# Expert stage of a fused attention and product-key kernel: scatter pieces issued one ahead of the up chunks, and low part 7 in front of product 8

### What does this kernel compute?

```python
fs, pk = jax.lax.top_k(all_sc, K)
fi = jnp.take_along_axis(all_idx, pk, axis=-1)      # 8 heads x 8 of 4096 experts a token
wd = expert_down[fi]
wu = expert_up[fi]
hidden = jax.nn.gelu(jnp.einsum('btd,bthkd->bthk', xn, wd), approximate=False)
hidden = hidden * jax.nn.relu(fs)
return jnp.einsum('bthk,bthkd->btd', hidden, wu)
```

### Which lines change?

In the first half of a block each scatter piece is issued one group of up chunks sooner: pieces 0 and 1 come before the first group, and piece 8 before the last group of tile 1 of the block before. Both halves are written as one loop; in the second half the order stays piece 9 + n, then group n. On VectorE the low part of piece 7 moves from behind the product of piece 8 to in front of it.

```diff
                     for n in range(NP):
+                        if n == 8:
+                            low(i, 7, first)
                         times_c(i, n)
                         if n in steps:
                             steps[n]()
-                        if n > 0:
+                        if n > 0 and n != 8:
                             low(i, n - 1, first)
                         if n == 9 and not first:
                             finish(i - 1, 1, isinstance(i, int) and i == 1)
...
-                    for n in range(8):
-                        c_piece(i, n, first)
-                        if not first:
+                    c_piece(i, 0, first)
+                    for n in range(NP):
+                        if n < NP - 1:
+                            c_piece(i, n + 1, first)
+                        if n >= 8:
+                            up(i, 0, 4 * (n - 8), 4, first)
+                        elif not first:
                             up(i - 1, 1, 4 * n, 4, second)
-
-                    c_piece(i, 8, first)
-                    for n in range(8):
-                        if n < 7:
-                            c_piece(i, 9 + n, first)
-                        up(i, 0, 4 * n, 4, first)
```

### What did one profiled run look like?

One profiled execution on the slowest core, in us unless ns is written; L12 is line 12 of the kernel. 1 busy time (PEld: TensorE's weight loads), 2 busy tenths in 40 slices (PEclk: granted clock), 3 DMA queues, 4 the chain that ended last, 5 costly groups with the idle time before them and its releaser, 6 DMA issues. The chain is left out here.

```text
span 1824.1 us, 45887 instructions
## 1 busy us (share of the span) xinstructions
PE 1683.6 (92%) x16962; PEld 1406.6 (77%) x16962; DVE 1543.7 (85%) x4710; ACT 837.2 (46%) x2030; POOL 128.3 (7%) x240
## 2 busy tenths in 40 slices
PE   6999999999999999999947599999999999999999
PEld 5667777677776677776736588898888888898888
DVE  5598888988888988888986788888898888888895
ACT  2655545555455545455516244444444334444442
POOL 1000001100011100011009000000000000000000
PEclk9999999999999999999968699999999999999999
DMA  5011110001110011100500000000000000000000
GB/s 189 12 32 39 39 37 30 19 31 39 37 39 25 18 37 39 37 30 19 217 22 16 7 17 24 8 19 22 22 22 22 22 16 22 10 18 22 22 22 12
DMA packets 47253, 60.41 MB, mean 33 GB/s; under 512 B 5744, under 2 KB 38512, under 8 KB 46704
## 3 DMA queue, kind: packets, MB, share of 16 engines
q1 hardware_dynamic: 47216, 59.92, 10.1%
HBM read 43.98 MB, written 15.93 MB: 33 GB/s over the span
## 5 line engine op out<-in xcount | busy, mean ns | idle before, releaser
L297 PE MATMUL ups<-upw_h,tok_l 128*128 128x256 f16 x1024 | 280.1, 273 | 29.8 <-DVE tok_l L1493 29.8
L1361 ACT ACTIVATE tok_h<-early 128x512 f16<-128x512 f32 x256 | 161.2, 630 | 315.3 <-DVE early L1485 315.3
L298 PE MATMUL ups<-upw_l,tok_h 128*128 128x256 f16 x1024 | 279.8, 273 | 0.0
L299 PE MATMUL ups<-upw_h,tok_h 128*128 128x256 f16 x1024 | 279.7, 273 | 0.0
L298 PE MATMUL dps<-zb,wd_h 128*128 128x256 f16 x1024 | 279.1, 273 | 0.0
L297 PE MATMUL dps<-zb,wd_l 128*128 128x256 f16 x1024 | 279.1, 273 | 0.0
L299 PE MATMUL dps<-zb,wd_h 128*128 128x256 f16 x1024 | 279.1, 273 | 0.0
L1485 DVE SCALAR_TENSOR_TENSOR early<-cps,g_s,early 128x512 f32<-128x512 f32 x256 | 191.1, 747 | 91.7 <-ACT early L1350 49.0
L1350 ACT ACTIVATE early<-dps,undo_d 128x512 f32<-128x512 f32 x256 | 176.0, 687 | 179.7 <-PE dps L299 178.4
L519 ACT ACTIVATE prob<-sim,negmax 128x144 f32<-128x144 f32 x512 | 188.4, 387 | 121.4 <-DVE negmax L805 121.4
L1493 DVE TENSOR_TENSOR tok_l<-early,tok_h 128x512 f16<-128x512 f32 x256 | 174.6, 682 | 1.6
(11 more groups left out here) (215 smaller groups left out, 3792.4 us busy)
## 6 DMA issues: line engine op xcount, KB each, us to landing
xin<-in_L_attn_x SPq DMA_DIRECT2D x17, 256.0 KB, 3.4
z_scratch<-zhl SPq DMA_DIRECT2D x16, 256.0 KB, 2.0
share<-in_L_ffn_expert_down SPq DMA_DIRECT2D x16, 256.0 KB, 2.6
share<-in_L_ffn_expert_up SPq DMA_DIRECT2D x16, 256.0 KB, 2.8
xres<-in_L_attn_x SPq DMA_DIRECT2D x16, 256.0 KB, 2.7
out<-y SPq DMA_DIRECT2D x32, 128.0 KB, 1.7
early<-in_L_ffn_expert_down SPq DMA_DIRECT2D x1, 4096.0 KB, 12.9
rows<-in_L_ffn_expert_up SPq DMA_DIRECT2D x1, 4096.0 KB, 22.3
```

The costliest lines, as they stand in the source:

```text
L297: pe.matmul(outp, wl, xh, start=first, stop=False)
L298: pe.matmul(outp, wh, xl, start=False, stop=False)
L299: return pe.matmul(outp, wh, xh, start=False, stop=last)
L1361: act.activation(tok_piece(tok_h, n), tok_piece(g, n), ACT.Copy).then_inc(tok_hi, 1)
```

### How fast was the old version?

| | |
|---|---|
| median of 3 runs | 1825.97 us (1825.71 to 1826.01) |
| profiled execution | 1825.9 us, span 1824.1 us |
| TensorE matmul busy | 1683.6 us, 92% |
| VectorE busy | 1543.7 us, 85% |
| ScalarE busy | 837.2 us, 46% |
| granted TensorE clock, mean | 0.98 |

### Faster or slower?

Change in run time: -0.5%.

The kernel with the change takes 1817.69 us (median of 5 runs, 1817.03 to 1817.91) against 1825.97 us before (5 runs, 1825.71 to 1827.13): 8.3 us less, ratio 0.995 with a 95% interval of 0.9938 to 0.9961. The profiled execution has a span of 1816.1 us, 8.0 us shorter, at the same mean granted clock of 0.98.

A forecast was written before the change was run, and what follows sets the result against it. TensorE was taken to bound the expert stage, waiting for VectorE's low part 7. 7.2 us over 15 blocks and 1.80 us in the first sum to 9.0 us; forecast 1817 us, between 1814.5 and 1820.5.

The forecast's parts named there:

- What bounds the stage: Expert stage: TensorE bounds it; its only repeated wait there is for low part 7 from VectorE, 29.8 us in 16 waits.
- 0.48 us and not 0.67: Steady block: product 8's 0.67 us leaves the chain, ScalarE's rounding limits low part 7 to 0.48 us sooner; 7.2 us over 15.
- The first block: First block: a build step of unit 3 also goes behind low part 7, which could start 1.80 us sooner.
- The sum: Steady blocks and first block together: 9.0 us, all on TensorE's path.
- Why earlier pieces are not used: First part of a block: VectorE has a backlog, so scatter pieces one ahead only reorder TensorE's work; counted as zero.
- The danger that was named: Tighter waits hold TensorE at pieces 4 and 8, half a microsecond each in 15 blocks; about 1832 us; chance of slower 0.02.
- over a microsecond early: Scatter pieces: each now waits for the product two pieces before it, and those products are over a microsecond early.
- the worth of zero for this part: Scatter pieces one ahead, with the second part's order kept and product 8 later costing nothing: counted as zero.

### Why was the prediction right?

In a block VectorE multiplies 16 scatter pieces with the Gelu (products 0 to 15); ScalarE rounds each product, and VectorE subtracts the rounded one to get its low part. A tile's up product on TensorE starts only when low parts 0 to 7 are there.

The main cause of the gain is the swap on VectorE. With low part 7 in front of product 8 and nothing else changed, the kernel took 1817.86 us; with the whole change it took 1817.69 us, and before 1825.97 us. The scatter pieces issued one ahead on TensorE are worth nothing that was measured: alone they gave a ratio of 1.0001 (0.9992 to 1.0011).

- **What bounds the stage.** The forecast was that TensorE's path sets the time, and that VectorE's low part of piece 7 is the one thing it waits for in each block. It was right. TensorE was busy for 96.7 of each 100 us, and its wait for that low part summed to 29.8 us. When the last build step of a unit, 1.13 us of VectorE, was moved behind low part 7 as well, the period of a block fell by 1.13 us, the kernel took 1800.9 us, and TensorE was busy for 99.9 of 100 us. The Trainium skill, "Perfetto Trace Analysis", section "Optimization Strategy", tells the reader to find the gaps on the engine one optimizes for, see which semaphore ends them, and make that dependency start sooner or finish faster. The traces agree: the one gap per block named its cause. Of what was taken out of its way the build step came back in full in the period, and the product with 0.48 us of its 0.67 us.

- **Why the swap gives 0.48 us and not 0.67.** The product that leaves the chain takes 0.67 us of VectorE, but low part 7 also needs ScalarE's rounding of product 7, which takes 0.63 us. The forecast took the later of the two. The trace shows it: low part 7 starts 0.03 us behind the end of that rounding (1382.65 against 1382.62), and the first up weights are loaded 2.18 us behind the start of product 7, where it was 2.66 us. Over 15 blocks that is 7.2 us, and the distance between the stage's first and last output step fell by just that, from 778.7 to 771.5 us.

- **The first block.** Its build steps stand elsewhere, so the swap puts one of them (1.13 us) behind low part 7 too, and the forecast was 1.80 us. The wait there fell from 5.0 to 3.2 us. The stretch from the start of the third one-hot unit's build to the first output step fell from 35.15 us (1007.61 to 1042.76) to 33.35 us (1008.51 to 1041.86). That these two traces show the full 1.80 us is in part luck: TensorE begins this up product at half clock, and how long it takes from there to the first output step depends on when the clock rises. It took 15.43 us before and 15.42 us after, but between 15.29 and 16.48 us in the four traces of the other kernels.

- **The sum.** 9.0 us were forecast on TensorE's path, and the wait fell by 8.9 us. The span fell by 8.0 us, because in the trace after that build started 0.90 us later, at a point where the two kernels have done the same work. The six traces scatter there: the build started between 1007.31 and 1008.88 us. The medians differ by 8.3 us, and 1817 us was forecast. Measured again beside the kernels of the experiments, the kernel before took 1826.85 us and the swap alone 9.0 us less.

- **Why earlier pieces are not used.** The forecast was that VectorE has a backlog in the first half of a block. It was right: from the first product of a block VectorE works without a gap until after the low part, since a build step of 2.28 us stands behind the first product, and in the old order the pieces were there in time. With a build step of 1.13 us taken out of that backlog the old order of the pieces still cost nothing (1800.81 against 1800.9 us); there piece 7 ended at 1373.74 and its product started at 1373.84. The Trainium skill, "PSUM — Partial Sum Buffer", section "Engine vs sequencer instructions", calls VectorE's queue strictly first in, first out. The trace agrees: in the kernel after, piece 8 is scattered early, and yet its product starts only behind low part 7, at 1383.27, although VectorE had a pause of about 0.1 us in front of that low part.

- **The danger that was named.** The pieces' waits could have held TensorE and brought 1832 us. They did not: with the new order of the pieces alone, TensorE's waits are the same 29.8 and 25.5 us as before, and none is new. The prediction said that each piece now waits for the product two pieces before it. That is not exact: with three buffers a piece k still waits for product k - 3, and what is new is that it stands one group of up chunks sooner. By the trace after, piece 4 starts at 1372.70 and product 1 has ended at 1371.52; piece 8 starts at 1379.81 and product 5 has ended at 1378.30. The margins are 1.18 and 1.51 us, so "over a microsecond early" held for the product three before, and the worth of zero for this part with it. For the product two before it would not have held: product 2 ends at 1372.78, 0.08 us behind the start of piece 4.

### What carries over to other kernels?

Where a fast engine waits once per block for the end of a slower engine's backlog, look at the order inside the backlog: everything that the awaited result does not need belongs behind it, and each such step comes back in full (here 1.13 us of 1.13) until the engine that waited has no wait left or another input of the awaited result becomes the later one (here 0.48 us of 0.67). The second limit is found before the change by laying the end of the other input (here ScalarE's rounding) beside the new start. Issuing inputs sooner to an engine that already has a backlog changed nothing here, and its timeline without a gap said so beforehand.

### What did the runs show of the hardware?

In the first block TensorE begins the up product at half clock, which the steady rows don't tell. Behind its first scatter pieces it is idle for 19.5 us, from 992.61 to 1012.12 us in the kernel after, and the granted clock falls from 1.00 to 0.50 (1.2 GHz) in that time. It stays there while TensorE scatters pieces with waits between them, and it is still there when the first up product begins. The timeline and windows (columns: PE, PEld, DVE, ACT and POOL busy, granted clock, DMA share, GB/s), kernel after:

```profile
994.00:996.00 2.00, 0.00 (x0) 0.00 (x0) 0.00 (x0) 0.00 (x0) 2.00 (x3) 1.00 0.00 0
998.00:1000.00 2.00, 0.00 (x0) 0.00 (x0) 0.00 (x0) 0.00 (x0) 2.00 (x3) 0.50 0.00 0
```

```profile
1026.44 0.40 PE L297 MATMUL ups<-upw_h,tok_l 128*128 128x256 f16 x1 [3.16 <-DVE tok_l L1493]
1026.62 0.42 PE L298 MATMUL ups<-upw_l,tok_h 128*128 128x256 f16 x1
```

```profile
1029.00:1030.00 1.00, 1.00 (x18) 0.98 (x17) 0.43 (x1) 0.50 (x1) 0.00 (x0) 0.50 0.00 0
1030.00:1031.00 1.00, 1.00 (x10) 0.83 (x8) 0.93 (x2) 0.15 (x1) 0.00 (x0) 0.86 0.00 0
1031.00:1032.00 1.00, 1.00 (x23) 0.94 (x22) 0.42 (x1) 0.48 (x1) 0.00 (x0) 1.00 0.00 0
```

A matmul takes 0.42 us there and 0.27 us later. In the kernel before, the up product began at 1027.33 and the clock rose between 1031 and 1032 us:

```profile
1031.00:1032.00 1.00, 1.00 (x10) 0.86 (x9) 1.00 (x2) 0.26 (x1) 0.00 (x0) 0.90 0.00 0
```

Here it began at 1026.44, and the rise (0.86) falls into 1030 to 1031. So between these two traces the rise moved along with the up product, and from the first up product to the first output step they took 15.43 and 15.42 us. It does not always move along. With the whole change and one more build step behind low part 7 in every block but the first, the first block's program is that of the kernel after, and the wait ahead of its up product is the same 3.2 us. There the up product began at 1025.24, and the rise came later behind it:

```profile
1030.00:1031.00 1.00, 1.00 (x7) 0.69 (x6) 0.22 (x1) 0.29 (x1) 0.00 (x0) 0.50 0.00 0
1031.00:1032.00 1.00, 1.00 (x21) 0.91 (x20) 0.11 (x1) 0.00 (x0) 0.00 (x0) 0.87 0.00 0
```

The first output step stood at 1041.72, 16.48 us behind the up product's start. A microsecond of difference in the first block between two traces can therefore be the moment of the rise alone.
